# A gated scan on one core: a last step rewritten in halves, and one load of x moved behind the first transfers that turn x

**Profile.** One profiled execution on the slowest core, in us unless ns is written; L12 is line 12 of the kernel. 1 busy time (PEld: TensorE's weight loads), 2 busy tenths in 40 slices (PEclk: granted clock), 3 DMA queues, 4 the chain that ended last, 5 costly groups with the idle time before them and its releaser, 6 DMA issues.

```text
span 411.4 us, 6590 instructions
## 1 busy us (share of the span) xinstructions
PE 400.0 (97%) x1950; PEld 190.2 (46%) x1950; DVE 338.8 (82%) x510; ACT 332.9 (81%) x544; POOL 262.5 (64%) x396
## 2 busy tenths in 40 slices
PE   8989999999999999999999999999999999999991
PEld 7744444444444444444444444444444444444441
DVE  5878899998878878888787887788878889998664
ACT  4987877887788788788778899988897899998561
POOL 5675687687766666576566666667656658555532
PEclk9999999999999999999999999999999999999998
DMA  7885337849997989999898999997989999998744
GB/s 233 223 263 154 72 56 200 164 136 197 202 245 140 242 154 206 191 200 223 161 243 146 207 241 213 229 208 188 199 208 197 260 158 207 249 192 175 153 102 102
DMA packets 174260, 77.54 MB, mean 188 GB/s; under 512 B 98956, under 2 KB 165004, under 8 KB 174220
## 3 DMA queue, kind: packets, MB, share of 16 engines
q1 hardware_dynamic: 173388, 76.44, 88.5%
q10 hardware_dynamic: 832, 0.66, 0.6%
HBM read 36.18 MB, written 16.78 MB: 129 GB/s over the span
## 4 chain that ended last, share of the span: by engine, by line
PE 90%; SPq 3%; POOL 2%; DVE 1%; issue 1%; DMA 1%; ACT 0%; DVEq 0%; POOLq 0%
PE py L1028 13%; PE pz L1016 13%; PE pz L1011 13%; PE ph L1011 13%; PE ph L1010 13%; PE pz L1010 13%; PE ph L1016 13%; SPq L331 2%; DMA w_natural<-in_L_attn_Wh_dram 1%; SPq L327 1%; POOL w_natural L493 1%; POOL a L513 0%; DVE h_first L877 0%; POOL n_lo L488 0%; DVE hy L882 0%
## 5 line engine op out<-in xcount | busy, mean ns | idle before, releaser
L513 POOL TENSOR_SCALAR a<-a 128x512 f32<-128x512 f32 x64 | 42.7, 667 | 90.7 <-ACT a L649 84.6
L1011 PE MATMUL ph<-x_hi,w_lo 128*128 128x512 f16 (+1 forms) x256 | 95.8, 376 | 0.0
L1010 PE MATMUL ph<-x_hi,w_hi 128*128 128x512 f16 (+1 forms) x256 | 95.8, 376 | 0.0
L1010 PE MATMUL pz<-x_hi,w_hi 128*128 128x512 f16 x252 | 95.5, 379 | 0.0
L1011 PE MATMUL pz<-x_hi,w_lo 128*128 128x512 f16 x252 | 95.5, 379 | 0.0
L508 POOL TENSOR_TENSOR out_sb<-out_sb,x_again 128x512 f32<-128x512 f32 x56 | 86.6, 1551 | 13.5 <-DMA x_again<-in_L_attn_x_dram 7.5
L644 ACT ACTIVATE z<-pz,cols,unscale 128x512 f32<-128x512 f32 x64 | 49.6, 775 | 48.2 <-PE pz L1016 48.2
L792 DVE TENSOR_TENSOR n_lo<-xn,n_hi 128x512 f16<-128x512 f32 x58 | 43.2, 747 | 33.1 <-ACT n_hi L584 33.1
L1016 PE MATMUL ph<-x_lo,w_hi 128*128 128x512 f16 (+1 forms) x264 | 66.1, 373 | 0.0
L1016 PE MATMUL pz<-x_lo,w_hi 128*128 128x512 f16 (+1 forms) x260 | 65.9, 376 | 0.0
L1028 PE MATMUL py<-x_q,kq 128*128 128x512 bf16 x256 | 64.1, 379 | 0.0
(11 more groups left out here) (99 smaller groups left out, 518.5 us busy)
## 6 DMA issues: line engine op xcount, KB each, us to landing
x_ring<-in_L_attn_x_dram SPq DMA_DIRECT2D x14, 1024.0 KB, 8.3
x_again<-in_L_attn_x_dram SPq DMA_DIRECT2D x56, 256.0 KB, 5.3
out_dram<-out_sb SPq DMA_DIRECT2D x56, 256.0 KB, 4.9
x_ring<-in_L_attn_x_dram SPq DMA_DIRECT2D x16, 256.0 KB, 4.3
out_dram<-x_ring SPq DMA_DIRECT2D x4, 256.0 KB, 4.1
out_dram<-out_sb SPq DMA_DIRECT2D x6, 128.0 KB, 2.5
w_natural<-in_L_attn_Wz_dram SPq DMA_DIRECT2D x4, 128.0 KB, 3.3
w_natural<-in_L_attn_Wh_dram SPq DMA_DIRECT2D x4, 128.0 KB, 3.8
```

Of the source, the lines that this page charges most:

```text
L1010: pe.matmul(dst, w_hi[:, w, kb, cut], x_hi[:, slot, tiles, kb], start=(kb == 0), stop=False)
L1011: pe.matmul(dst, w_lo[:, w, kb, cut], x_hi[:, slot, tiles, kb], start=False, stop=False)
```

**Starting point.**

- median of 3 runs: 412.57 us (412.42 to 412.88)
- the profiled execution, its own time: 413.24 us
- its span in the profile: 411.4 us
- TensorE busy: 400.0 us (97%)
- VectorE busy: 338.8 us (82%)
- ScalarE busy: 332.9 us (81%)
- GpSimd busy: 262.5 us (64%)
- share of TensorE on the chain that ended last: 90%

**Computes.**

```python
xn = layernorm(x)                                  # x: 4 x 2048 x 512, float32
z = sigmoid(xn @ Wz.T + bz)                        # 512 x 512
h_tilde = xn @ Wh.T + bh
h[t] = (1 - z[t] + 1e-8) * h[t-1] + z[t] * h_tilde[t]     # along the 2048 tokens of each batch
x_q = fp8_e4m3(bf16(xn) / s_in);  k_q = fp8_e4m3(kernel / s_k)
y = bf16((x_q @ k_q) * (s_in * s_k)) + bias
out = x + h + y
```

**Modification.** In the last step, pz too is computed in halves of 256 tokens. The py of step 63 is computed one step earlier, ahead of the py of step 62, and its y is transposed and added to x on its own before the last scan. The scale that turns the scan's result back is put into z (by ScalarE) and into the start of the scan (by VectorE), so that the last scan's result is transposed and added to the output with no addition of y in between. The four stores of each half are shared by the queues of SyncE and ScalarE. Of the loads of x, that of the fourth group is issued behind the four transfers that turn the second group; before, SyncE issued it right behind that of the third group. The diff leaves out a hunk of blank lines.

```diff
@@ -157,6 +159,7 @@
         y_bf = sb("y_bf", [P, 2, GT], BF16)
         y_biased = sb("y_biased", [P, 2, GT], BF16)
         hy = sb("hy", [P, 2, GT], F32)
+        h_start = sb("h_start", [P, 1], F32)
         out_sb = sb("out_sb", [P, 2, BLOCKS, P], F32)
 
         pz = ps("pz", [P, 2, TT, P], F32)
@@ -235,10 +238,16 @@
         turned_back = sem("turned_back")
         out_ready = sem("out_ready")
 
+        y_wide_ready = sem("y_wide_ready")
+        h_start_ready = sem("h_start_ready")
+        pz_half_done = sem("pz_half_done")
+        z_half_ready = sem("z_half_ready")
+        z_scaled_ready = sem("z_scaled_ready")
+        one_minus_z_half_ready = sem("one_minus_z_half_ready")
+        a_half_ready = sem("a_half_ready")
         ph_half_done = sem("ph_half_done")
         b_half_ready = sem("b_half_ready")
         h_half_ready = sem("h_half_ready")
-        hy_half_ready = sem("hy_half_ready")
         half_turned_back = sem("half_turned_back")
         out_half_ready = [sem(f"out_half{i}_ready") for i in range(2)]
 
@@ -250,6 +259,10 @@
 
         HALVES = [slice(0, TT // 2), slice(TT // 2, TT)]
         LAST = STEPS - 1
+
+        def y_place(k):
+
+            return 2 * LAST - 1 - k if k >= LAST - 1 else k
 
         def x_tile(t):
             return x[:, t // TT % X_SLOTS, t % TT]
@@ -308,6 +321,9 @@
 
         def w_rows(w, quad):
             return (wz_in, wh_in)[w].rearrange("(i b e) d -> i e b d", i=QUADS, b=EB)[quad]
+
+        def half_tokens(half):
+            return slice(HALVES[half].start * P, HALVES[half].stop * P)
 
         def half_blocks(half):
             return slice(HALVES[half].start * P // BLOCK, HALVES[half].stop * P // BLOCK)
@@ -414,6 +430,7 @@
                     turn_first(x_lo, n_lo, second_lo_ready, 2, 0, first_lo_turned)
                     turn_first(x_hi, n_hi, n_hi_ready, 4, 1, first_hi_turned)
                     turn_first(x_lo, n_lo, n_lo_ready, 2, 1, first_lo_turned)
+                    load_group(X_SLOTS)
                 if s % EB == 1 and 2 <= s // EB + 1 < G:
                     turn_hi(s // EB + 1)
                 if s == Q_STEP[0]:
@@ -421,13 +438,12 @@
                 for g in range(G):
                     if s == AGAIN_STEP[g]:
                         load_again(g)
-                if s % EB == 0 and s // EB + 3 < G:
+                if s % EB == 0 and X_SLOTS < s // EB + 3 < G:
                     load_group(s // EB + 3)
-            sp.wait_ge(out_ready, LAST)
-            sp.wait_ge(out_half_ready[0], 1)
-            store_last(sp, 0, range(QUADS))
-            sp.wait_ge(out_half_ready[1], 1)
-            store_last(sp, 1, range(QUADS // 2))
+            sp.wait_ge(out_ready, LAST + 1)
+            for half in range(len(HALVES)):
+                sp.wait_ge(out_half_ready[half], 1)
+                store_last(sp, half, range(QUADS // 2))
             sp.wait_ge(stored[0], 16 * QUADS * (G // 2))
             sp.wait_ge(stored[1], 16 * QUADS * (G // 2 - 1))
             sp.wait_ge(last_stored, 16 * QUADS * len(HALVES))
@@ -504,7 +520,7 @@
                 g, eb = k // EB, k % EB
                 if eb == 0:
                     wait_again(pool, g)
-                pool.wait_ge(turned_back, k + 1)
+                pool.wait_ge(turned_back, y_place(k) + 1)
                 nc.gpsimd.tensor_tensor(columns(eb, out_of(g)), columns(eb, out_of(g)), columns(eb, again_of(g)),
                                         ALU.add).then_inc(out_ready, 1)
 
@@ -512,6 +528,12 @@
                 pool.wait_ge(one_minus_z_ready, s + 1)
                 nc.gpsimd.tensor_scalar(a[:, s % GATE_SLOTS], a[:, s % GATE_SLOTS], 1.0, A_EPS,
                                         ALU.mult, ALU.add).then_inc(a_ready, 1)
+
+            def gate_half(s, half):
+                tokens = half_tokens(half)
+                pool.wait_ge(one_minus_z_half_ready, half + 1)
+                nc.gpsimd.tensor_scalar(a[:, s % GATE_SLOTS, tokens], a[:, s % GATE_SLOTS, tokens], 1.0, A_EPS,
+                                        ALU.mult, ALU.add).then_inc(a_half_ready, 1)
 
             def tile(t):
                 scales_of(t)
@@ -541,7 +563,7 @@
             normalise(8)
             normalise(9)
             gate(2)
-            for s in range(EB - 1, STEPS):
+            for s in range(EB - 1, LAST):
                 gate(s)
                 for k in backs(s - 1):
                     add_x(k)
@@ -549,13 +571,15 @@
                     cast_kernel(KERNEL_ROUND[s - 1])
                 for t in stats_at(s):
                     tile(t)
-                if s == LAST:
-                    for k in backs(s)[:-1]:
-                        add_x(k)
-                    blocks = half_blocks(0)
-                    pool.wait_ge(half_turned_back, 1)
-                    nc.gpsimd.tensor_tensor(columns(s % EB, out_of(G - 1), blocks), columns(s % EB, out_of(G - 1), blocks),
-                                            columns(s % EB, again_of(G - 1), blocks), ALU.add).then_inc(out_half_ready[0], 1)
+            add_x(LAST)
+            gate_half(LAST, 0)
+            add_x(LAST - 1)
+            gate_half(LAST, 1)
+            blocks = half_blocks(0)
+            pool.wait_ge(out_ready, LAST)
+            pool.wait_ge(half_turned_back, 1)
+            nc.gpsimd.tensor_tensor(columns(EB - 1, out_of(G - 1), blocks), columns(EB - 1, out_of(G - 1), blocks),
+                                    in_blocks(hy[:, 0])[:, blocks], ALU.add).then_inc(out_half_ready[0], 1)
 
         @block.scalar
         def _(act):
@@ -625,11 +649,11 @@
                                      scale=s_inverse[:, 1:2]).then_inc(kv_ready, 1)
 
             def scale_y(k):
-                act.wait_ge(py_done, k + 1)
+                act.wait_ge(py_done, y_place(k) + 1)
                 nc.scalar.activation(y_bf[:, k % 2], flat(py[:, k % 2]), ACT.Copy, scale=s_product[:]).then_inc(y_ready, 1)
 
             def bias_y(k):
-                act.wait_ge(y_ready, k + 1)
+                act.wait_ge(y_ready, y_place(k) + 1)
                 if k >= 2:
                     act.wait_ge(hy_ready, k - 1)
                 nc.scalar.activation(y_biased[:, k % 2], y_bf[:, k % 2], ACT.Identity,
@@ -648,6 +672,25 @@
                     act.wait_ge(h_ready, s - GATE_SLOTS + 1)
                 nc.scalar.activation(a[:, s % GATE_SLOTS], z[:, s % GATE_SLOTS], ACT.Identity, scale=-1.0,
                                      bias=1.0).then_inc(one_minus_z_ready, 1)
+
+            def widen_y(k):
+
+                act.wait_ge(y_biased_ready, y_place(k) + 1)
+                act.wait_ge(turned_back, k - 1)
+                nc.scalar.activation(hy[:, k % 2], y_biased[:, k % 2], ACT.Copy).then_inc(y_wide_ready, 1)
+
+            def gate_half(s, half):
+                tokens = half_tokens(half)
+                act.wait_ge(pz_half_done, half + 1)
+                act.wait_ge(b_ready, s - GATE_SLOTS + 2)
+                nc.scalar.activation(z[:, s % GATE_SLOTS, tokens], flat(pz[:, (s + half) % 2, HALVES[half]]), ACT.Sigmoid,
+                                     scale=unscale[:, 0, s % EB:s % EB + 1], bias=cols[:, s % EB:s % EB + 1]).then_inc(z_half_ready, 1)
+                act.wait_ge(z_half_ready, half + 1)
+                act.wait_ge(h_ready, s - GATE_SLOTS + 1)
+                nc.scalar.activation(a[:, s % GATE_SLOTS, tokens], z[:, s % GATE_SLOTS, tokens], ACT.Identity, scale=-1.0,
+                                     bias=1.0).then_inc(one_minus_z_half_ready, 1)
+                nc.scalar.activation(z[:, (s + 1) % GATE_SLOTS, tokens], z[:, s % GATE_SLOTS, tokens], ACT.Copy,
+                                     scale=unscale[:, 1, s % EB:s % EB + 1]).then_inc(z_scaled_ready, 1)
 
             sum_rows(0, 0)
             sum_rows(1, 0)
@@ -697,12 +740,19 @@
                 for t in round_at(s):
                     to_f8(t)
                     cast_q(t)
+                if s == LAST - 1:
+                    scale_y(LAST)
+                    bias_y(LAST)
+                    widen_y(LAST)
                 for k in backs(s):
                     scale_y(k)
                     bias_y(k)
-            act.wait_ge(out_ready, LAST)
-            act.wait_ge(out_half_ready[1], 1)
-            store_last(act, 1, range(QUADS // 2, QUADS))
+            gate_half(LAST, 0)
+            gate_half(LAST, 1)
+            act.wait_ge(out_ready, LAST + 1)
+            for half in range(len(HALVES)):
+                act.wait_ge(out_half_ready[half], 1)
+                store_last(act, half, range(QUADS // 2, QUADS))
 
         @block.vector
         def _(dve):
@@ -849,7 +899,7 @@
 
             def add_y(k):
                 dve.wait_ge(h_ready, k + 1)
-                dve.wait_ge(y_biased_ready, k + 1)
+                dve.wait_ge(y_biased_ready, y_place(k) + 1)
                 v.scalar_tensor_tensor(hy[:, k % 2], h_of(k), unscale[:, 1, k % EB:k % EB + 1],
                                        y_biased[:, k % 2], ALU.mult, ALU.add).then_inc(hy_ready, 1)
```

(60 more changed lines are left out.)

**Effect.** The kernel needs nearly the same time, 0.2% less.

The kernel after takes 411.8 us (median of 15 runs, 411.44 to 412.37) where the kernel before takes 412.7 us (15 runs, 412.42 to 413.05). The ratio is 0.998, with a 95% interval of 0.9973 to 0.9987: 0.9 us less by the medians, 0.8 by the ratio, and at most 1.1. The forecast was 410.4 us, 409.7 to 411.5.

The account below looks back on a forecast made before the run. TensorE was taken to bound the kernel, busy for 400.0 of 411.4 us. From 412.57 us, 0.9 for the start and 1.3 for the end were subtracted, giving 410.4 us, between 409.7 and 411.5.

Parts of the forecast that it names:

- First failed step: At the start, VectorE idles 0.92 us until x of the third group lands, and TensorE then idles 1.04 us.
- The price: At the start, the moved load lands the third group about 2 us earlier; TensorE's wait shrinks to about 0.15: 0.9 us saved.
- The step behind it: At the start, letting TensorE begin its unbroken run earlier shortens the time; 0.9 us was counted for this.
- Second failed step: At the end, VectorE's chain loses two additions of y, 0.48 and 0.49 us, and the last stores go out earlier.
- The sum for the end: After the last product, the last pair of stores goes out near 405.65 us, done near 406.7, not 408.02: 1.3 us less.
- the last step's half products: In the last step, half steps of the projections fill TensorE as before, so the last products come at the same time.
- GpSimd's longer list: In the last step, GpSimd's two additions of x and two half gates should stay just ahead of VectorE.
- the fourth group's late load: Issued near 35 us, first used at 42.95, taking 8.7: VectorE may wait up to a microsecond; TensorE needs it four steps later.
- The case for slower: The fourth group, sharing engines with the fifth, holds VectorE 3 us and delays TensorE: 413.5 us; chance of slower 0.06.

**Why the prediction was wrong: one wait of one execution, and a chain in front of busy DMA engines.**

**The main cause.** The gain, 0.8 us (ratio 0.998, 0.9973 to 0.9987), is made in the main by the stores of the last step, which go out on the queues of SyncE and ScalarE, two and two for each half; before, SyncE issued six of the eight. With this sharing alone the kernel took 412.36 us beside 412.88 (ratio 0.9984, 0.9975 to 0.9993). With all the rest of the change but the old sharing it took 413.21 beside 412.88 (1.0009, 0.9997 to 1.002): no gain. With only the load of x moved it took 412.81 beside 412.55 (1.0006, 0.9997 to 1.0015). The forecast gave 0.9 us to the load and 1.3 to the last step: 2.2 in all.

**First failed step: that x of the third group is waited for.** The forecast read 0.92 us of VectorE and 1.04 us of TensorE, waiting behind it, from the one trace of the kernel before, and took them as the kernel's. Three more executions with the load in its old place (a second one of the same kernel, one with only the last step rewritten, one with only the stores shared out) show neither wait. In the first traced execution SyncE spent 3.52 us on issuing four weight loads, 1.83 in the second, and x landed at 25.7 instead of 23.8 us. At 413.24 us it lay above all 15 runs of that kernel timed beside the kernel after (at most 413.05), though 7 of 29 runs of it in a later series were longer still.

The price was not the error. A trace with only the load moved has the same slow issues (3.55 us) and as early a VectorE; there x landed 1.3 us sooner (the forecast had about 2), neither engine waits, and TensorE turns its weight at 27.59 instead of 28.50 us, 0.91 us earlier, where the forecast had 0.9. That is one pair of traces. But the timed runs with only the load moved gained nothing (at most 0.1 us by the interval). How often the wait comes in runs that were not traced is not shown; it was in one of four traces.

**The step behind it was right.** A wait there does reach the end. With the fourth group loaded ahead of the third, VectorE waited 1.94 us, TensorE turned its weight 1.58 us later than in an execution without the wait, its last product ended 1.58 us later, and the kernel took 414.64 us beside 412.88. From that turn to the end of the last product all eight traces take 374.5 us, so what the start loses or gains is neither made good nor added to. So it was the presence of the wait that was misread, not its price.

**Second failed step: that VectorE's chain sets the end.** The forecast shortened the chain by the two additions of y, moved the last stores with it, and took the time behind the last issue as fixed. The chain did become shorter, 3.72 to 2.77 us behind the last product. But the end is set by the stores. They begin with the first half, which the rewritten step brought forward by only 0.19 us, and from their first packet to their last the DMA engines are busy (a share of 0.95 to 1.00). Measured in each trace from the end of the last product (us; the spans are read to 0.1 us, so the last two columns are good to 0.05):

| kernel | first store issued | from there to the end of the span | sum |
|---|---|---|---|
| before (two executions) | 1.97, 1.97 | 6.45, 6.49 | 8.42, 8.46 |
| load moved alone | 1.97 | 6.56 | 8.53 |
| old step, new sharing | 1.97 | 5.87 | 7.84 |
| new step, old sharing, load moved | 1.79 | 7.03 | 8.82 |
| new step and sharing, old load | 1.78 | 5.94 | 7.72 |
| after | 1.78 | 5.88 | 7.66 |

The sharing saves 0.6 us of the second column (6.5 to 5.9), the shorter chain 0.2 us of the first; together 0.8, as much as the ratio shows. With the new sharing the second column is the same for the old step and the new one (5.87 and 5.88), though VectorE's last operation comes 0.95 us earlier in the new. So the rest of what VectorE saves is lost: its second half is ready earlier, but waits for engines that still store the first.

The sum for the end had the last pair of issues done 1.3 us earlier, 3.7 us behind the last product where it had been 5.0; it was done at 4.1, as the last issues of the two queues took 0.86 and 0.87 us. And the time from the last issue to the end of the span was not fixed: 3.4 us before, 3.6 after, 3.2 with the sharing alone, 2.5 with the new step and the old sharing.

With the old sharing the earlier second half did not shorten the end at all: SyncE's six issues took 4.53 instead of 3.07 us, and the stores moved at 195 instead of 216 GB/s. That is one trace, of one of the two slowest of twelve runs. That the ScalarE stores of the second half then run into SyncE's of the first is how I read it; no run took that apart.

**What the sharing does.** It is not only time of issuing. From the first packet of the stores to the last the 16 DMA engines showed a busy share of 0.95 to 1.00 in either sharing. But the same 1.05 MB moved at a mean of 216 and 218 GB/s in two executions of the kernel before, and at 249 with only the sharing changed. The Trainium skill, DMA: Bandwidth & Descriptors, section Issuing engines are not separate DMA queues, says that transfers of several issuing engines run on the same 16 DMA engines and interleave, and that starting them from several engines saves only the time to initiate them. For these stores the measurement differs, and it decides: the mean rate rose by about 15% on engines that were busy already. Why is not shown. It is not the number of queues alone: within the kernel before, SyncE's stores alone moved 183 GB/s in one half microsecond and 275 in another, and the stores of both queues 172 in a third.

**What held.** TensorE's run is unbroken to the end, the last step's half products and GpSimd's longer list delay nothing (VectorE's chain starts 1.22 us ahead of the end of the last product, 1.17 before), and the fourth group's late load doesn't hold VectorE: its statistics start at 41.87 us with no wait. The case for slower, in which that load delays TensorE, didn't come about.

**What to carry to other kernels.**

A wait near the start that hangs on a transfer's landing can differ from one execution to the next, as it did here: look at it in a second execution, or ask whether the profiled one lies above the others, before its size goes into a sum. Behind the last computation, look at whether the DMA engines are busy from the first store to the last. Where they are, as in this kernel, an earlier first store or faster stores shorten the end, and a shorter chain to the later stores doesn't. Sharing the stores that end a kernel over two issuing queues from the first one on was worth 0.5 to 0.7 us here; that is worth trying elsewhere, not taking for granted.

**What the runs showed of the hardware that was not expected.**

- The same eight stores of 128 KB moved at different mean rates by how the two queues shared them: 216 and 218 GB/s in the kernel before, 249 and 246 with four on each queue from the first on, 195 with the new step and the old sharing. The busy share was 0.95 to 1.00 in all of them, and within the kernel before 172 and 275 GB/s went with shares of 0.90 and 1.03. So a busy share near 1 does not mean that the engines move all that they can. What sets the rate is open.
- In seven of the eight traces SyncE's queue lost 0.8 to 1.7 us at one of its early issues, between 12 and 14 us: at the weight loads in four (3.52 us for four of them in one execution of the kernel before, 1.83 in the next), at loads of x in two, at a scale's in one. So the same program started its later transfers at times that differ by some tenths of a microsecond: the load of x of the third group at 17.00 and 16.63 us in two executions of one kernel.
